# The first FFN's shared expert in two halves of the tokens, the second half after the routed experts

## The chip, the cores and the metric

The kernel runs on one core of one Trainium2 chip. The metric is the device time of one execution in microseconds (us). Before the change it is 801.03 us, the median of three runs (800.13 to 801.12). Its engines are TensorE (PE), VectorE (DVE), ScalarE (ACT), GpSimd (POOL) and SyncE (SP, which only issues DMAs); each works through a queue of its own in program order, and semaphores tie the queues together.

## The reference, cut to what matters

Four blocks follow each other on x, which has 4 batches of 256 tokens of 128 numbers (1024 tokens):

```
x = x + attention0(ctx, layernorm(x))      # 16 heads, 512 + 256 keys
x = x + ffn0(layernorm(x))                 # 32 experts, 4 for each token
x = x + attention1(layernorm(x), ctx, ctx) # one head, relu in place of softmax
x = x + ffn1(layernorm(x))                 # 32 small experts, 8 for each token

# ffn0, h = layernorm(x):
shared = (silu(h @ sg) * (h @ su)) @ sd    # 128 -> 256 -> 128, every token
routed = sum over a token's 4 experts of gate * expert(h)   # places limited to 160 for each expert
ffn0   = shared + routed
```

The change touches `shared` of ffn0 alone. What is computed stays the same.

## The kernel before, in words

All is float32, but for a few helpers. Tokens lie in eight tiles of 128 (`x_tok`, `h_tok`), the transposed normalized tokens in `hT` (128 x 1024, so a half of the tokens is 512 columns).

Each engine has its program written out by hand, in one order. After the first attention (L803) the order is this.

*Routing.* VectorE works out the scores, the top four experts, and from TensorE's position matmuls (L833) the slot of each pair of token and expert. The destinations are ready at L1575.

*Scatter.* GpSimd issues 32 indirect DMAs (L534, one for each tile and choice) that store the tokens' rows into the slots in DRAM. SyncE waits for all of them, then loads the first eight experts' slots (L351).

*The shared expert.* `shared_up(v)` (L818) multiplies one block of 128 hidden columns with one half of the tokens, for gate and up: two matmuls of 512 columns. ScalarE's `shared_silu(v)` (L1211) takes the Silu of the one and VectorE multiplies it with the other (L1581) into `hsT`. Two of the four steps come ahead of the position matmuls, two behind. Then TensorE computes the second attention's keys and values (L846 to L853), whose end SyncE also waits for before it loads the down weights of the first eight experts (L346, into the tile that held the context). Then come 16 down matmuls (L860) into two banks, and VectorE adds each bank to `x_tok` (L1586). TensorE waits for both additions ahead of the experts.

*Experts.* TensorE turns an expert's 160 slots (L877), multiplies up (L888) and down (L898); ScalarE copies and takes the Silu (L1237, L1243), VectorE multiplies and copies out (L1596, L1605), SyncE loads weights and slots and stores the results (L357).

*Gather.* When all results are stored, GpSimd issues 32 indirect gathers (L543), four for each tile. Between them, at fixed places, stand `ln_pow` steps (L496, L497), which turn a block's variance into the reciprocal root for a layernorm: behind gather 10 and gather 18 (counted from 0) for the second attention's blocks 0 and 1, behind 27 and 30 for the second FFN's. VectorE's `combine_tile(i)` (L1622) waits for tile i's four gathers and adds them to `x_tok`, weighted by the gate. A block is two tiles: statistics (L1489, L1492), `ln_pow` on GpSimd, normalization (L1338), transposes on TensorE (L947), copy on ScalarE (L1205), queries (L918, L1257), scores (L928, L1265), mask (L1635), weighted sum (L938), addition (L1641), and the same again for the router of the second FFN (L953, L961, L1648).

*Second FFN.* It goes by the two halves of the tokens. The first half starts at `up1(0)` (L994, L999) as soon as the blocks 0 and 1 are transposed, while VectorE still chooses its experts; blocks 2 and 3 of the second attention are worked in between the first half's units.

Of the kernel before, what the change touches and what calls it, by code (L numbers as in the profile page):

```python
# [15 lines left out]
def build(nc, A, out):  # L16
    f32, bf16, u8, u32 = mybir.dt.float32, mybir.dt.bfloat16, mybir.dt.uint8, mybir.dt.uint32
    ALU = mybir.AluOpType
    ACT = mybir.ActivationFunctionType
    AX = mybir.AxisListType  # L20

    P = 128
    NB, S, D = A["x"].shape
    SC = A["ctx_1024"].shape[1]
    XT = NB * S // P
# [15 lines left out]
    HT = HID // P  # L41
# [9 lines left out]
    with ctx:  # L51
# [36 lines left out]
        x_tok = sb("x_tok", [P, XT, D])  # L88
# [10 lines left out]
        w_sh0 = sb("w_sh0", [D, 2, HID])  # L99
        w_shd0 = sb("w_shd0", [P, HT, D])  # L100
# [58 lines left out]
        sg_t = [ff0[:, p, :] for p in range(2)]  # L159
        hsT = ctx_tok[:, :, :].rearrange("p t d -> p (t d)").rearrange("p (j n) -> p j n", j=HT)  # L160
# [30 lines left out]
        HALF = XT // 2  # L191
# [16 lines left out]
        PS = ctx.enter_context(nc.psum_tensor("PS", [P, 8, 512], f32))  # L208
# [376 lines left out]
        def _(pe):  # L585
# [229 lines left out]

            def shared_up(v):  # L818
                j, half = v // 2, v % 2
                if v >= 2:  # L820
                    pe.wait_ge(sh_mul, v - 1)
                for a in range(2):
                    last = t.matmul(PS[:, 2 + 2 * a + v % 2, :], w_sh0[:, a, j * P:(j + 1) * P],
                                    hT[:, half * 512:(half + 1) * 512], start=True, stop=True)
                last.then_inc(sh_filled, 1)

            shared_up(0)
            shared_up(1)
# [4 lines left out]
                    last = t.matmul(PS[:, 7, i * NE:(i + 1) * NE], earlier[:, :] if j == i else ones_b[:, :],  # L833
                                    sel_b[:, j, :], start=(j == 0), stop=(j == i))
            last.then_inc(pos_ready, 1)
            shared_up(2)
            shared_up(3)

            pe.wait_ge(ld_k1, 48)
            pe.wait_ge(ld_bc, 64)  # L840
            for f in range(8):
# [11 lines left out]
                        last = t.matmul(PS[:, bank, cols], ones_f[0:1, :], bv_b[0:1, :],  # L853
                                        start=False, stop=True, skip_group_check=True)
                last.then_inc(kv1_filled, 1)
            pe.wait_ge(sh_mul, 4)
            pe.wait_ge(kv1_kept, 8)
            for i in range(XT):
                for j in range(HT):
                    last = t.matmul(PS[:, i // 4, (i % 4) * P:(i % 4 + 1) * P], hsT[:, j, i * P:(i + 1) * P],  # L860
                                    w_shd0[:, j, :], start=(j == 0), stop=(j == HT - 1))
                if i % 4 == 3:
                    last.then_inc(sh_down, 1)


            pe.wait_ge(sh_added, 2)

            def expert(e, k, up, down, turn_in=True):

# [51 lines left out]
            def scores1(b):  # L921
                pe.wait_ge(qp_ready, b + 1)
                if b:
                    pe.wait_ge(s2_relu, 2 * b)
                for c in range(2):
                    for kt in range(2):
                        col = b * SC + (2 * c + kt) * P
                        last = t.matmul(PS[:, 5 + c, kt * S:(kt + 1) * S], kpT[:, col:col + P],  # L928
                                        qpT[:, b * S:(b + 1) * S], start=True, stop=True)
                    last.then_inc(s2_filled, 1)  # L930

            def weigh1(b):
                pe.wait_ge(s2_masked, 2 * b + 2)
                if b > 1:
                    pe.wait_ge(logits_ready, b)
                for qt in range(QT):
                    for kt in range(CTB):
                        last = t.matmul(PS[:, B1_BANK[b], qt * D:(qt + 1) * D], lg[b % 2][:, kt, qt * P:(qt + 1) * P],  # L938
                                        vp[:, b * CTB + kt, :], start=(kt == 0), stop=(kt == CTB - 1))
                last.then_inc(o2_filled, 1)  # L940

            def turn1(b):
                pe.wait_ge(ln_norm[1], QT * (b + 1))
                if b:
                    pe.wait_ge(qp_ready, b)
                for i in range(QT):
                    last = t.transpose(PS[:, 4, i * P:(i + 1) * P], h_tok[:, QT * b + i, :], ident[:, :])  # L947
                last.then_inc(ln_T[1], 1)

            def turn2(b):  # L950
                pe.wait_ge(ln_norm[2], QT * (b + 1))
                for i in range(QT):
                    last = t.transpose(PS[:, B1_BANK[b], (QT + i) * P:(QT + i + 1) * P], h_tok[:, QT * b + i, :], ident[:, :])  # L953
                last.then_inc(ln_T[2], 1)
# [26 lines left out]
            def up1(v):  # L981

                h, u = divmod(v, UNITS)
                cols = hT[:, h * 512:(h + 1) * 512]
                if u == 0:
                    rows, w_gate, w_up = I2, w_sh1[:, 0, :], w_sh1[:, 1, :]
                    pe.wait_ge(ln_evac[2], 2 * h + 2)
                else:
                    rows = P
                    w_gate, w_up = (f_w[u - 1][:, a, :, :].rearrange("d e i -> d (e i)") for a in range(2))  # L990
                    pe.wait_ge(w_slot[u - 1], NE // RING * 48 + 48)
                if v:
                    pe.wait_ge(f_silu, v)
                t.matmul(PS[0:rows, 0, :], w_gate, cols, start=True, stop=True).then_inc(f_filled, 1)  # L994
                if u == 1:
                    pe.wait_ge(f_h, v)
                elif v:
                    pe.wait_ge(f_gated, n_gated(v - 1))
                t.matmul(PS[0:rows, 1, :], w_up, cols, start=True, stop=True).then_inc(f_filled, 1)  # L999
# [22 lines left out]
            turn1(0)  # L1022
            queries1(0)
            scores1(0)
            turn1(1)
            queries1(1)
            scores1(1)
            weigh1(0)
            weigh1(1)
            turn2(0)  # L1030
            route1(0)
            turn2(1)
# [41 lines left out]
        def _(act):  # L1074
# [128 lines left out]
            def keep_hT(k, b, src):  # L1203
                act.wait_ge(ln_T[k], b + 1)
                s_.activation(hT[:, S * b:S * (b + 1)], src, ACT.Copy).then_inc(ln_evac[k], 1)  # L1205
# [2 lines left out]
            for b in range(NB):  # L1208
                keep_hT(0, b, PS[:, b % 2, 0:S])

            def shared_silu(v):  # L1211
                act.wait_ge(sh_filled, v + 1)
                if v >= 2:
                    act.wait_ge(sh_mul, v - 1)
                s_.activation(sg_t[v % 2][:, :], PS[:, 2 + v % 2, :], ACT.Silu).then_inc(sh_silu, 1)

            shared_silu(0)
            shared_silu(1)
            act.wait_ge(top_ready, 1)
            s_.activation(gate[:, :, :], gate[:, :, :], ACT.Exp).then_inc(gexp_done, 1)  # L1220
            shared_silu(2)
            shared_silu(3)
            for f in range(8):
                act.wait_ge(kv1_filled, f + 1)
                src = PS[:, f % 2, :]
# [34 lines left out]
            def relu_scores1(b):  # L1260
                for c in range(2):
                    act.wait_ge(s2_filled, 2 * b + c + 1)
                    if b >= 2:
                        act.wait_ge(o2_filled, b - 1)
                    s_.activation(lg[b % 2][:, 2 * c:2 * c + 2, :], PS[:, 5 + c, :].rearrange("p (k q) -> p k q", k=2),  # L1265
                                  ACT.Relu, scale=float(D) ** -0.5).then_inc(s2_relu, 1)
# [24 lines left out]
            keep_hT(1, 0, PS[:, 4, 0:S])  # L1291
            keep_queries1(0)
            relu_scores1(0)
            keep_hT(1, 1, PS[:, 4, 0:S])
            keep_queries1(1)
            relu_scores1(1)
# [30 lines left out]
        def _(dve):  # L1327
# [158 lines left out]
            def stats(k, b):  # L1486
                tiles = range(QT * b, QT * (b + 1))
                for i in tiles:
                    last = v_.bn_stats(st[:, i, :], x_tok[:, i, :])  # L1489
                link(last)  # L1490
                for i in tiles:
                    v_.bn_aggr(mv[:, i, :], st[:, i, :]).then_inc(ln_stats[k], 1)  # L1492
# [82 lines left out]
            v_.tensor_scalar(dest_in[:, :, :], posk[:, :, :], 1e6, None, ALU.add).then_inc(dest_ready, 1)  # L1575
            link(v_.tensor_tensor(gate[:, :, :], gate[:, :, :], keep[:, :, :], ALU.mult))

            for v in range(4):
                j, half = v // 2, v % 2
                dve.wait_ge(sh_silu, v + 1)  # L1580
                v_.tensor_tensor(hsT[:, j, half * 512:(half + 1) * 512], sg_t[v % 2][:, :], PS[:, 4 + v % 2, :],  # L1581
                                 ALU.mult).then_inc(sh_mul, 1)
            for i in range(2):
                dve.wait_ge(sh_down, i + 1)
                rows = x_tok[:, 4 * i:4 * i + 4, :]
                v_.tensor_tensor(rows, rows, PS[:, i, :].rearrange("p (t d) -> p t d", t=4), ALU.add) \  # L1586
                    .then_inc(sh_added, 1)


            def expert(e, k, up, down):  # L1590
# [22 lines left out]
                    expert(e0 + k, k, True, True)  # L1613
            expert(NE, 0, True, True)
            expert(NE + 1, 1, False, True)
            dve.wait_ge(sh_added, 2)

            def combine_tile(i):

                dve.wait_ge(gathered[i], 16 * K0)  # L1620
                for k in range(K0):
                    link(v_.scalar_tensor_tensor(x_tok[:, i, :], yg[:, i, k, :], gate[:, i, k:k + 1],  # L1622
                                                 x_tok[:, i, :], ALU.mult, ALU.add))

            def combine(b):

                for i in range(QT * b, QT * (b + 1)):
                    combine_tile(i)
# [81 lines left out]
            combine(0)  # L1710
            stats(1, 0)
            layernorm(1, 0)
            combine(1)
            stats(1, 1)
            add_mask(0)
            layernorm(1, 1)
# [3 lines left out]
            layernorm(2, 0)  # L1720
            attended1(1)
            stats(2, 1)
            combine_tile(4)
            layernorm(2, 1)
            logits(0)
# [48 lines left out]
```

## Time and profile before

| what | value |
|---|---|
| median of three runs | 801.03 us (800.13 to 801.12) |
| the profiled execution: time, span | 800.3 us, 798.4 us |
| TensorE matmul busy | 673.0 us, 84% of the span |
| VectorE, ScalarE, GpSimd busy | 61%, 44%, 49% |
| indirect stores into the slots | 32, from 503.86 to 543.74 us |
| the experts, first transpose to last store | 548.0 to 622.1 us |
| indirect gathers | 32, from 623.0 to 670.5 us |

The profile is of one execution; times are in us from the start of its span. A row of the timeline or of the chain of waits begins with start and duration. In the timeline a bracket at the end holds the idle time of the engine ahead of the row and what ended it. A matmul in float32 appears as two records. The granted clock of TensorE is a share of 2.4 GHz, so 0.50 is its lower level, 1.2 GHz.

### The profile page before, as it was taken

What the parts mean: (1) busy time and instruction counts of PE and PEld (TensorE: products, weight loads), DVE (VectorE), ACT (ScalarE), POOL (GpSimd) and SP (SyncE); (2) the same over time, 40 slices, a digit from 0 to 9 for tenths busy, and PEclk for the clock granted to TensorE, in tenths of its full rate; (3) what the DMA queues carried; (4) which work ended last, traced back from release to release, by engine and by line L of the source; (5) the groups of instructions that cost most, each with busy time, mean ns of one, the idle gap of its engine ahead of it and who ended that gap; (6) DMA issues with size and microseconds to landing.
All of it is one profiled execution on the core that took longest, in us unless ns stands there. A gap on an engine that the chain in (4) does not pass through costs nothing.

```text
span 798.4 us, 13389 instructions
## 1 busy us (share of the span) xinstructions
PE 673.0 (84%) x4935; PEld 502.7 (63%) x4935; DVE 489.1 (61%) x859; ACT 349.6 (44%) x671; POOL 387.6 (49%) x402
## 2 busy tenths in 40 slices
PE   1668999999999999999998883795999054999897
PEld 1446767777677777777766581475999033666564
DVE  6636888788887888878788658301334235544654
ACT  1335757667675666756666302201333012233221
POOL 4356676766767666676766135572000676041000
PEclk9559999999999999999999996757999657899999
DMA  8800000000000000000000014123773630000000
GB/s 270 237 1 2 1 2 1 2 1 2 1 2 1 2 1 1 2 1 1 2 1 1 2 36 123 35 73 84 208 211 78 153 91 27 1 1 1 10 5 14
DMA packets 55770, 33.65 MB, mean 42 GB/s; under 512 B 13825, under 2 KB 54264, under 8 KB 55578
## 3 DMA queue, kind: packets, MB, share of 16 engines
q1 hardware_dynamic: 51722, 28.53, 12.7%
q0 software_dynamic: 2048, 3.28, 1.5%
q10 hardware_dynamic: 1936, 0.99, 0.5%
q8 instruction: 40, 0.66, 0.3%
q14 instruction: 24, 0.20, 0.1%
HBM read 25.83 MB, written 7.86 MB: 42 GB/s over the span
## 4 chain that ended last, share of the span: by engine, by line
PE 67%; POOL 8%; DVE 8%; ACT 8%; issue 6%; DMA 3%; SPq 0%; POOLq 0%; DVEq 0%; ACTq 0%
PE PS L734 11%; PE PS L719 10%; PE PS L632 9%; PE PS L888 4%; ACT pT L1163 4%; PE PS L1007 4%; PE PS L667 4%; PE PS L994 3%; PE PS L712 3%; PE PS L999 3%; PE PS L898 3%; POOL slots_in L534 3%; PE PS L684 3%; ACT v_cur L1172 2%; POOL oT L543 2%
## 5 line engine op out<-in xcount | busy, mean ns | idle before, releaser
L1446 DVE TENSOR_REDUCE negm<-PS 128x1 bf16<-128x768 f32 x128 | 116.4, 952 | 28.6 <-PE PS L684 28.6
L632 PEld LDWEIGHTS PS<-w_qkv,actT 128*128 128x128 f32 x896 | 109.3, 198 | 24.1 <-issue 24.1
L632 PE MATMUL PS<-w_qkv,actT 128*128 128x128 f32 x896 | 121.4, 289 | 2.9 <-DVE actT L1401 2.9
L464 POOL TENSOR_TENSOR rk<-ssm,neg_half 128x8 f32<-128x8 f32 x64 | 106.2, 1660 | 5.3
L719 PE MATMUL PS<-kqT 64*128 64x256 f32 x768 | 99.5, 379 | 0.0
L734 PE MATMUL PS<-pT,v_cur 128*64 128x256 f32 x768 | 90.0, 383 | 0.6 <-issue 0.6
L1161 ACT ACTIVATE pT<-PS,mask_bias 128x512 f32<-128x512 f32 x128 | 80.8, 684 | 16.4 <-PE PS L719 16.4
L1163 ACT ACTIVATE pT<-PS 128x512 f32<-128x512 f32 x64 | 34.7, 594 | 108.3 <-PE PS L719 108.3
L719 PEld LDWEIGHTS PS<-kqT 64*128 64x128 f32 x768 | 74.3, 190 | 9.5
L462 POOL TENSOR_SCALAR ssm<-ss 128x8 f32<-128x8 f32 x64 | 16.2, 253 | 128.3 <-DVE ss L1436 125.7
L543 POOL DMA_INDIRECT oT<-slots_out,dest_out x32 | 32.9, 1029 | 87.3 <-DMA slots_out<-actT 78.3
L734 PEld LDWEIGHTS PS<-pT,v_cur 128*64 128x64 f32 x768 | 52.6, 137 | 33.4 <-issue 10.6
L467 POOL TENSOR_TENSOR kn<-kq_raw,rk 128x512 f32<-128x512 f32 x64 | 66.9, 1046 | 5.0
L1413 DVE CAST kqTb<-kqT 128x1024 bf16<-128x1024 f32 x32 | 37.8, 1181 | 48.5 <-ACT kqT L1148 48.5
L1454 DVE RECIPROCAL rcT<-PS 128x256 f32<-128x256 f32 x32 | 55.9, 1748 | 7.2 <-PE PS L738 7.2
L1436 DVE TENSOR_REDUCE ss<-kq_sq 128x8 f32<-128x512 f32 x64 | 43.5, 681 | 14.8 <-ACT kq_sq L1136 13.0
L1289 ACT ACTIVATE w_qkv<-PS,vec 128x512 f32<-128x512 f32 (+1 forms) x34 | 23.4, 687 | 58.6 <-PE PS L994 58.6
L1129 ACT ACTIVATE kq_raw<-PS 128x512 f32<-128x512 f32 x64 | 38.2, 598 | 16.3 <-PE PS L632 16.3
L477 POOL TENSOR_TENSOR p_sum<-pT 128x512 f32<-128x512 f32 x32 | 40.9, 1277 | 9.2 <-ACT pT L1161 9.2
L1694 DVE SCALAR_TENSOR_TENSOR w_qkv<-PS,vec,w_qkv 128x512 f32<-128x512 f32 (+1 forms) x34 | 25.4, 747 | 32.0 <-PE PS L999 25.4
L480 POOL TENSOR_TENSOR p_sum<-p_sum,pT 128x512 f32<-128x512 f32 x32 | 41.0, 1280 | 5.9 <-ACT pT L1161 1.6
L1596 DVE TENSOR_TENSOR actT<-actT,PS 128x320 f32<-128x320 f32 x32 | 15.6, 487 | 44.8 <-ACT actT L1243 44.8
(241 smaller groups left out, 1232.8 us busy)
## 6 DMA issues: line engine op xcount, KB each, us to landing
slots_in<-zero_row SPq DMA_DIRECT2D x1, 2560.0 KB, 11.3
w_qkv<-slots_in SPq DMA_DIRECT2D x32, 80.0 KB, 2.2
slots_out<-actT SPq DMA_DIRECT2D x32, 80.0 KB, 1.9
w_g<-in_L_ffn_wg SPq DMA_DIRECT2D x16, 128.0 KB, 2.8
w_u<-in_L_ffn_wu SPq DMA_DIRECT2D x16, 128.0 KB, 2.9
oT<-in_L_ffn_wg SPq DMA_DIRECT2D x16, 128.0 KB, 2.5
oT<-in_L_ffn_wu SPq DMA_DIRECT2D x16, 128.0 KB, 2.5
pT<-in_L_ffn_wd SPq DMA_DIRECT2D x16, 128.0 KB, 3.0
```

The source lines that it names most:

```text
L464: link(g.tensor_tensor(rk[:, 8 * j:8 * j + 8], ssm[:, 8 * j:8 * j + 8], neg_half[:, 0:8], ALU.pow))
L467: g.tensor_tensor(kn[:, 4 * j:4 * j + 4, :].rearrange("p t (h d) -> p t h d", h=2), kq_raw[:, 4 * j:4 * j + 4, :].rearrange("p t (h d) -> ...
L480: g.tensor_tensor(acc, acc, pT[:, (6 * m + 2) % P_RING, :, :], ALU.add).then_inc(pool_added, 1)
L543: g.indirect_dma_start(out=yg[:, t, k, :], out_offset=None, in_=slots_out[:, :], in_offset=bass.IndirectOffsetOnAxis(ap=dest_out[:, t, k:k ...
L632: last = t.matmul(PS[:, bank, i * P:(i + 1) * P], actT[:, m // HP, tile_i * P:(tile_i + 1) * P], w_qkv[:, a, cols], start=True, stop=True)
L719: last = t.matmul(PS[:, E_BANK + h, c * S:(c + 1) * S], kqT[m % 2][rows, col:col + P], kqT[m % 2][rows, NKEY:NKEY + S], start=False, stop= ...
L734: t.matmul(PS[h * DH:(h + 1) * DH, O_BANK, 0:S], v_cur[m % 2][:, c, h, :], pT[:, (6 * m + c) % P_RING, h, :], start=(c == 0), stop=(c == K ...
L1161: ins = s_.activation(pT[:, (6 * m + tile_i) % P_RING, :, :], src, ACT.Exp, bias=mask_bias[:, col:col + 1])
L1163: ins = s_.activation(pT[:, (6 * m + tile_i) % P_RING, :, :], src, ACT.Exp)
L1436: v_.tensor_reduce(ss[:, 8 * j:8 * j + 8], kq_sq[:, 4 * j:4 * j + 4, :].rearrange("p t (h d) -> p (t h) d", h=2), AX.X, ALU.add) \
L1446: v_.tensor_reduce(negm[:, i, h:h + 1], PS[:, M_BANK + 2 * h:M_BANK + 2 * h + 2, 0:NKEY // 2], AX.XY, ALU.max, negate=True).then_inc(m_rea ...
L1454: v_.reciprocal(rcT[:, :], PS[:, O_BANK, S:2 * S]).then_inc(rc_done, 1)
```

## The change

The steps of the shared expert are renumbered: steps 0 and 1 are the two hidden blocks of the early half of the tokens, steps 2 and 3 those of the late half. The early half stays where the shared expert was: both ups ahead of the position matmuls, and the down matmuls of its four tiles (into bank 0) behind the keys and values. TensorE and VectorE wait for its addition ahead of the experts and the gather.

The late half moves behind the experts. TensorE computes its ups behind the scores of the second attention's block 0, into banks 0 to 3, and its down matmuls behind the weighted sum of block 1. ScalarE takes both Silu behind the relu of block 0's scores. VectorE does both multiplies between the combination of tile 2 and that of tile 3, and the addition ahead of the combination of tile 4. The first matmul of the second FFN waits for that addition too, for it writes bank 0.

```diff
-            def shared_up(v):
-                j, half = v // 2, v % 2
-                if v >= 2:
-                    pe.wait_ge(sh_mul, v - 1)
+            def shared_up(k):
+                half, j = divmod(k, HT)
+                banks = ((2, 4), (3, 5), (0, 1), (2, 3))[k]
...
+            def shared_down(half, bank):
+                pe.wait_ge(sh_mul, HT * (half + 1))
+                for q in range(HALF):
+                    i = HALF * half + q
+                    for j in range(HT):
+                        last = t.matmul(PS[:, bank, q * P:(q + 1) * P], hsT[:, j, i * P:(i + 1) * P],
+                                        w_shd0[:, j, :], start=(j == 0), stop=(j == HT - 1))
+                last.then_inc(sh_down, 1)
...
             last.then_inc(pos_ready, 1)
-            shared_up(2)
-            shared_up(3)
...
-            pe.wait_ge(sh_mul, 4)
             pe.wait_ge(kv1_kept, 8)
...
-            pe.wait_ge(sh_added, 2)
+            shared_down(0, 0)
+            pe.wait_ge(sh_added, 1)
...
+                else:
+                    pe.wait_ge(sh_added, 2)
                 t.matmul(PS[0:rows, 0, :], w_gate, cols, start=True, stop=True).then_inc(f_filled, 1)
...
             scores1(0)
+            shared_up(2)
+            shared_up(3)
             turn1(1)
             queries1(1)
             scores1(1)
             weigh1(0)
             weigh1(1)
+            shared_down(1, 0)
             turn2(0)
...
             act.wait_ge(top_ready, 1)
             s_.activation(gate[:, :, :], gate[:, :, :], ACT.Exp).then_inc(gexp_done, 1)
-            shared_silu(2)
-            shared_silu(3)
...
             relu_scores1(0)
+            shared_silu(2)
+            shared_silu(3)
             keep_hT(1, 1, PS[:, 4, 0:S])
...
+            shared_gated(0)
+            shared_gated(1)
+            shared_add(0)
...
-            combine(1)
+            combine_tile(2)
+            shared_gated(2)
+            shared_gated(3)
+            combine_tile(3)
             stats(1, 1)
...
             stats(2, 1)
+            shared_add(1)
+            dve.wait_ge(sh_added, 2)
             combine_tile(4)
```

`shared_gated(k)` waits for `shared_silu(k)` and multiplies (512 columns); `shared_add(half)` waits for that half's down matmuls and adds a bank (512 columns) to four tiles of `x_tok`.

## Rows read from the trace of the kernel before

**Rows 1.** The page, busy time of each engine: us, share of the span, instructions.
```profile
PE 673.0 (84%) x4935; PEld 502.7 (63%) x4935; DVE 489.1 (61%) x859; ACT 349.6 (44%) x671; POOL 387.6 (49%) x402
```

**Rows 2.** Timeline, 543 to 549: the last indirect store, the first expert's transposes.
```profile
543.74 0.97 POOL L534 DMA_INDIRECT slots_in<-h_tok,dest_in  x1 [0.30 <-issue]
...
548.01 1.04 PE L877 MATMUL PS<-ident,w_qkv 80*128 80x80 f32 x4 [8.53 <-DMA w_qkv<-slots_in]
```

**Rows 3.** Timeline, 503 to 541: the shared expert under the scatter.
```profile
503.75 5.62 PE L823 MATMUL PS<-hT,w_sh 128*128 128x512 f32 x8 [4.51 <-DVE ctx_tok L1581]
...
510.04 0.69 DVE L1581 TENSOR_TENSOR ctx_tok<-ff,PS 128x512 f32<-128x512 f32 x1 [1.15 <-ACT ff L1215]
...
532.47 3.97 SPq L346 DMA_DIRECT2D ctxT<-in_L_ffn_wd  x8
...
533.22 6.26 PE L860 MATMUL PS<-w_shd,ctx_tok 128*128 128x128 f32 x32 [0.78 <-ACT vp L1229]
...
539.52 0.69 DVE L1586 TENSOR_TENSOR x_tok<-x_tok,PS 128x512 f32<-128x512 f32 x1 [1.82 <-PE PS L860]
```

**Rows 4.** Timeline, 549 to 552: ScalarE at the experts' start.
```profile
549.09 0.30 ACT L1237 ACTIVATE actT<-PS 128x160 f32<-128x160 f32 x1 [0.23 <-PE PS L877]
...
551.45 0.44 ACT L1243 ACTIVATE actT<-PS 128x320 f32<-128x320 f32 x1 [2.06 <-PE PS L888]
```

**Rows 5.** Timeline, ScalarE: loads of its table.
```profile
485.67 1.28 ACT L1220 ACT_TABLE_LOAD   x1
...
494.69 0.23 ACT L1220 ACTIVATE gate<-gate 128x32 f32<-128x32 f32 x1 [7.74 <-DVE gate L1547]
...
672.97 1.28 ACT L1289 ACT_TABLE_LOAD   x1
674.28 0.68 ACT L1289 ACTIVATE w_qkv<-PS,vec 64x512 f32<-64x512 f32 x1
```

**Rows 6.** Chain of waits, 647 to 686: start, us, engine, what, line.
```profile
647.04 0.36 DVE x_tok L1622
...
669.39 0.61 DVE h_tok L1338 x2
...
681.00 1.81 PE PS L994 x2
682.82 1.71 PE PS L999 x2
684.52 1.40 PE PS L1007 x8
```

**Rows 7.** Timeline, 642 to 673.
```profile
642.27 3.78 PE L928 MATMUL PS<-actT,kpT 128*128 128x256 f32 x8 [0.57 <-ACT actT L1257]
...
649.45 0.57 POOL L496 TENSOR_SCALAR ve<-mv 128x2 f32<-128x2 f32 x1 [0.36 <-DVE mv L1492]
...
658.10 3.73 PE L938 MATMUL PS<-vp,actT 128*128 128x128 f32 x32
...
664.86 0.69 PE L953 MATMUL PS<-ident,h_tok 128*128 128x128 f32 x2 [3.03 <-DVE h_tok L1338]
...
665.86 1.48 DVE L1622 SCALAR_TENSOR_TENSOR x_tok<-oT,gate,x_tok 128x128 f32<-128x128 f32 x4
...
671.31 1.04 PE L961 MATMUL PS<-w_r,hT 128*128 128x32 f32 x4 [0.56 <-ACT hT L1205]
```

**Rows 8.** Windows: length, then busy time of PE, PEld, DVE, ACT, POOL; granted clock; DMA.
```profile
504.00:508.00 4.00, 4.00 (x6) 1.68 (x7) 0.29 (x1) 1.49 (x2) 3.09 (x4) 0.54 0.10 33
...
548.00:552.00 4.00, 3.98 (x16) 3.62 (x17) 0.09 (x1) 1.16 (x4) 0.00 (x0) 0.50 0.44 122
552.00:556.00 4.00, 4.00 (x36) 4.00 (x35) 1.54 (x4) 1.26 (x4) 0.00 (x0) 1.00 0.27 62
...
644.00:646.00 2.00, 2.00 (x5) 1.06 (x4) 0.00 (x0) 0.60 (x1) 1.51 (x2) 0.50 0.72 176
...
684.00:686.00 2.00, 2.00 (x12) 1.55 (x12) 0.75 (x1) 0.00 (x0) 0.00 (x0) 0.71 0.00 0
```

More of the change, by code:

```diff
@@ L814, in _ @@
             route(NB - 1)
-            def shared_up(v):
-                j, half = v // 2, v % 2
-                if v >= 2:
-                    pe.wait_ge(sh_mul, v - 1)
+            def shared_up(k):
+                half, j = divmod(k, HT)
+                banks = ((2, 4), (3, 5), (0, 1), (2, 3))[k]
                 for a in range(2):
-                    last = t.matmul(PS[:, 2 + 2 * a + v % 2, :], w_sh0[:, a, j * P:(j + 1) * P],
+                    last = t.matmul(PS[:, banks[a], :], w_sh0[:, a, j * P:(j + 1) * P],
                                     hT[:, half * 512:(half + 1) * 512], start=True, stop=True)
                 last.then_inc(sh_filled, 1)
+            def shared_down(half, bank):
[6 more added lines that the diff above has]
+                last.then_inc(sh_down, 1)
             shared_up(0)
@@ L855, in _ @@
                 last.then_inc(kv1_filled, 1)
-            pe.wait_ge(sh_mul, 4)
             pe.wait_ge(kv1_kept, 8)
[L858 to L863, printed above, removed]
-            pe.wait_ge(sh_added, 2)
+            shared_down(0, 0)
+            pe.wait_ge(sh_added, 1)
             def expert(e, k, up, down, turn_in=True):
@@ L1209, in _, with shared_silu @@
                 keep_hT(0, b, PS[:, b % 2, 0:S])
[L1211 to L1215, printed above, removed]
+            def shared_silu(k):
+                act.wait_ge(sh_filled, k + 1)
+                if k >= 2:
+                    act.wait_ge(sh_mul, k - 1)
+                s_.activation(sg_t[k % 2][:, :], PS[:, (2, 3, 0, 2)[k], :], ACT.Silu).then_inc(sh_silu, 1)
             shared_silu(0)
@@ L1576, in _, with shared_gated, shared_add @@
             link(v_.tensor_tensor(gate[:, :, :], gate[:, :, :], keep[:, :, :], ALU.mult))
[L1578 to L1581, printed above, removed]
+            def shared_gated(k):
+                half, j = divmod(k, HT)
+                dve.wait_ge(sh_silu, k + 1)
+                v_.tensor_tensor(hsT[:, j, half * 512:(half + 1) * 512], sg_t[k % 2][:, :], PS[:, (4, 5, 1, 3)[k], :],
                                  ALU.mult).then_inc(sh_mul, 1)
[L1583 to L1586, printed above, removed]
+            def shared_add(half):
+                dve.wait_ge(sh_down, half + 1)
+                rows = x_tok[:, HALF * half:HALF * (half + 1), :]
+                v_.tensor_tensor(rows, rows, PS[:, 0, :].rearrange("p (t d) -> p t d", t=HALF), ALU.add) \
                     .then_inc(sh_added, 1)
+            shared_gated(0)
+            shared_gated(1)
+            shared_add(0)
             def expert(e, k, up, down):
@@ L1615, in _ @@
             expert(NE + 1, 1, False, True)
-            dve.wait_ge(sh_added, 2)
+            dve.wait_ge(sh_added, 1)
             def combine_tile(i):
```

## The prediction

> **What bounds the kernel now.** I read the page first, then the chain of waits from the end of the first attention onward, then the timeline and the windows of two stretches. The page says TensorE is busy 84% of the span [rows 1], but that is an average over stages, and neither stretch that this change touches is bound by TensorE. In the first, the chain runs through GpSimd: 32 indirect stores of tokens into the expert slots, the last issued at 543.74, then its landing, the load of the slots, and only then TensorE at 548.01 [rows 2]. In the second, GpSimd issues the 32 indirect gathers of the experts' results, and the chain alternates between them and the row statistics that GpSimd computes at fixed places among them. It works its queue in order: at 649.45 the `ln_pow` step behind gather 18 had already waited 0.36 us for VectorE's variance [rows 7], and gather 19 cannot issue before it is done. TensorE, ScalarE and VectorE have much idle time in both stretches. So work removed from the first is worth what it holds up there, and work added to the second costs what it makes GpSimd, or the last step of the chain, wait.
>
> **What is removed from the scatter's time.** Two shared ups (4 matmuls of 512 columns), two Silu on ScalarE, two multiplies on VectorE, 8 of the 16 down matmuls and one of two additions. Before, they lie under the scatter: the second pair of ups runs from 503.75, the down step from 533.22, and VectorE adds the last half from 539.52 to 540.21 [rows 3]. The experts' first transpose waits for the slots until 548.01 [rows 2]. That is 7.8 us of slack already, and more slack is worth nothing: gain 0. A loss is excluded as well, since all that stays starts no later than before. The second attention's keys and values move up behind the position matmuls; their end is also what SyncE waits for ahead of eight down-weight loads, from 532.47 on [rows 3]. These come earlier, still ahead of the same wait for the scatter: 0. TensorE idles longer ahead of the experts, but the granted clock was 0.50 (1.2 GHz) in their first 4 us anyway and 1.00 behind [rows 8]; if it rises a microsecond sooner or later, half of that is won or lost: 0, ends -0.5 and +0.5.
>
> **ScalarE's table.** Between the gate's exponential and the experts the old order has a Silu, and with it a table load under the scatter. In the new one the first Silu behind the exponential is that of the first expert, so one load of 1.28 us [rows 5] moves there. The load for L1220 ran at 485.67 while its own activation waited until 494.69 [rows 5], so I expect the moved one right behind the second copy of turned tokens, which ends at 549.09 + 0.30 = 549.39. It would be done at 550.67; the Silu is first wanted at 551.45 [rows 4]. The first expert's matmuls hide it: 0; without that cover up to 1.28.
> The Trainium skill (ScalarE: Activation LUTs, "What ACT_TABLE_LOAD costs") gives 1.28 us for the load and about 1.38 us of drain for every switch. By its 2.66 us the load would end at 552.05, 0.6 us late. The trace shows no drain behind the load: the one at 672.97 ends at 674.25 and its Silu starts at 674.28 [rows 5].
>
> **What is added to the gather's time, and the wait.** VectorE's queue becomes: combine tile 2, shared multiply 2, shared multiply 3, combine tile 3. Before, tile 3 started at 647.04 [rows 6], as soon as its last gather had landed. Now it stands behind two multiplies, and these behind TensorE and ScalarE.
> TensorE comes to the two ups when block 0's scores end, at 642.27 + 3.78 = 646.05 [rows 7]. One matmul of 512 columns costs 1.71 us at the low clock [rows 6], so four cost 6.84, and 3.42 at the full clock, twice as fast. All full they end at 649.47, all low at 652.89. In between: the clock was still 0.50 in 644 to 646. In three stretches of steady work that began at the low clock it rose 3.9 us behind the start (503.75; a mean of 0.54 in 504 to 508 puts the rise at 507.7), 4.0 (548.01; 0.50 to 552, then 1.00) and 4.2 (681.00; 0.71 in 684 to 686 puts it at 685.2) [rows 2, 3, 6, 8]. I take the latest, as an estimate: 642.27 + 4.2 = 646.47. So 0.42 us run at half speed, worth 0.21, and the other 3.21 at full: end 649.68.
> Behind the last up come its Silu and multiply. In the old place the second up ended at 503.75 + 5.62 = 509.37 and its multiply at 510.04 + 0.69 = 510.73 [rows 3]: 1.36 us, and 0.04 to the next VectorE instruction. Tile 3 thus starts at 649.68 + 1.40 = 651.08 instead of 647.04, **4.04 us late**. The ends are 3.83 (full clock throughout) and 7.25 (low throughout).
> Who waits: behind tile 3 on VectorE stand the statistics of block 1; for these waits the `ln_pow` behind gather 18 [rows 7]; behind it on GpSimd stand gathers 19 to 31 and the `ln_pow` steps behind 27 and 30, the last of which releases VectorE's normalization at 669.39 [rows 6], the router's matmuls at 671.31 [rows 7] and the second FFN. GpSimd waited there before, so nothing swallows the delay, and both branches behind the statistics start later together: the 4.04 us pass whole.
>
> **The rest of it.** The half down step, 8 matmuls of 128 columns, follows block 1's weighted sum, which ends at 658.10 + 3.73 = 661.83 [rows 7]. Half of the old 6.26 us [rows 3] is 3.13, at a mostly low clock; by the 16 such matmuls in 3.73 at the full one it is 1.87. So it ends at 663.7 to 664.96 in old times, and the next transpose ran at 664.86 [rows 7]: 0, at worst 0.1. The half addition, 0.69 us [rows 3], goes ahead of tile 4 on VectorE, which ran from 665.86 to 667.34 [rows 7]; VectorE's next step on the chain is at 669.39, so 2.05 us of idle time cover it: 0, and 0.74 if that cover fails. The second FFN's first matmul waits for that addition, done near 666.7, over 4 us before it is reached: 0. The Silu steps lie inside the 1.36 us counted. Nothing is added on GpSimd or SyncE.
>
> **Sum.** The profiled execution took 800.3 with a span of 798.4; 800.3 + 0 + 0 + 4.04 + 0 = 804.34. The median of the three timed runs is 801.03, 0.73 above it, so in those terms the forecast is **805.1 us**.
>
> **Rivals.**
> (a) *The clock does not rise during the two ups.* The delay is then 7.25 and the time 801.03 + 7.25 = 808.3. For it: in this stretch the clock stayed at 0.50 until 646 although TensorE had been busy since 642.27. Against: none of the three stretches took longer than 4.2 us, and the ups follow the scores without a gap. Chance 14%.
> (b) *The added work keeps TensorE's clock up and pays for itself: not slower.* The half down step closes part of the gap between 661.83 and 664.86. If the clock then held at full into the second FFN, the chain's pieces of block 1's transposes (0.69, as block 0's), the router (1.04), and the matmuls at 681.00, 682.82 and 684.52 (4.92) would halve [rows 6, 7]: 6.65 / 2 = 3.3 us back, 801.8. It decides from 2.5 us given back, where less than 0.2% is left. Against it: the pauses behind 665 are set by GpSimd's and VectorE's statistics, not by TensorE, and stay as long. Chance 6%.
> (c) *The table load is not hidden.* If it is issued only when the first expert's ups are done, at 551.45, all experts come 1.28 us later: 806.4. It costs from the point where the load starts later than 551.45 - 1.28 = 550.17, and by the forecast it has only 0.78 us to spare. Against it: L1220's load went ahead of its activation's wait. Chance 6%. By the drain that the Trainium skill adds (same page and section) it would be 805.7.
> (d) *The change frees the experts' start.* Had they waited for the shared expert, taking out the pair of ups would start them up to 5.62 us sooner [rows 3]: 805.1 - 5.6 = 799.5. The chain shows them on the slots' load, 7.8 us behind the last of the shared work. Chance 4%.
>
> **How the numbers follow.** The forecast has 70%; its own range is 804.3 (full clock at once, experts 0.5 sooner) to 806.4 (addition and table partly bare). The range takes in (a)'s time and cases of (b) that give back 2 us: 803.0 to 808.4. About 0.2%, 1.6 us, can be told from no change here. Slower: the forecast, (a) and (c), 90%, and 2% for cases of (b) that give back less than 2.5: 92%. Same: the rest of (b) and a part of (d), 5%. Faster: the rest of (d), 3%.
>
> **What would show it.** On VectorE: tile 3's combination starts 3.8 to 4.5 us behind the landing of its last gather, right behind the second shared multiply. On GpSimd: idle for some 4.4 us ahead of the `ln_pow` behind gather 18, against 0.36. The first slot load and the first expert come at the same times as before and the experts take as long; the second FFN's first matmul comes some 4 us later. I am wrong if tile 3 starts on time, if gather 19 issues on time although tile 3 is late, or if the stretch ahead of the experts becomes shorter.

## The result: 805.03 us, slower, as forecast

| | before | changed |
|---|---|---|
| median of seven runs each | 800.98 us (799.03 to 801.84) | 805.03 us (803.35 to 807.94) |
| ratio to the kernel before, 95% interval | | 1.0054 (1.0033 to 1.0074) |
| profiled execution: time, span | 800.3, 798.4 us | 803.35, 801.5 us |

The page of the changed kernel shows no engine busier or idler than before; compare the line with [rows 1].
```profile
PE 672.9 (84%) x4935; PEld 502.3 (63%) x4935; DVE 489.0 (61%) x859; ACT 349.8 (44%) x671; POOL 387.9 (48%) x402
```

**The scatter and the experts' start.** Timeline of the changed kernel, 527 to 552. VectorE's last shared work is over at 528.47, not at 540.21 [rows 3]; the last store and the first transposes come 0.42 and 0.53 us sooner [rows 2], as does the first store (503.44, before at 503.86). ScalarE's table load has come between the second copy and the first Silu [rows 4, 5].
```profile
527.78 0.69 DVE L1591 TENSOR_TENSOR x_tok<-x_tok,PS 128x512 f32<-128x512 f32 x1 [23.90 <-PE PS L831]
...
543.32 0.97 POOL L534 DMA_INDIRECT slots_in<-h_tok,dest_in  x1 [0.30 <-issue]
...
547.48 1.16 PE L876 MATMUL PS<-ident,w_qkv 80*128 80x80 f32 x4 [19.74 <-DMA w_qkv<-slots_in]
...
549.00 1.28 ACT L1245 ACT_TABLE_LOAD   x1
...
550.91 0.44 ACT L1245 ACTIVATE actT<-PS 128x320 f32<-128x320 f32 x1 [0.63 <-PE PS L887]
```

**Tile 3.** Timeline of the changed kernel, 640 to 655. The rows are block 0's scores, the four matmuls of the ups, the second Silu and the second multiply, tile 3 and its neighbours, and GpSimd's `ln_pow` behind gather 18 with 5.04 us of idle time ahead of it, where it had 0.36 [rows 7].
```profile
640.96 3.78 PE L927 MATMUL PS<-actT,kpT 128*128 128x256 f32 x8 [0.56 <-ACT actT L1259]
...
644.54 4.66 PE L822 MATMUL PS<-hT,w_sh 128*128 128x512 f32 x8
...
649.23 0.60 ACT L1219 ACTIVATE ff<-PS 128x512 f32<-128x512 f32 x1 [1.12 <-PE PS L822]
649.86 0.69 DVE L1585 TENSOR_TENSOR ctx_tok<-ff,PS 128x512 f32<-128x512 f32 x1 [0.96 <-ACT ff L1219]
650.47 1.51 DVE L1631 SCALAR_TENSOR_TENSOR x_tok<-oT,gate,x_tok 128x128 f32<-128x128 f32 x4
...
652.87 0.57 POOL L496 TENSOR_SCALAR ve<-mv 128x2 f32<-128x2 f32 x1 [5.04 <-DVE mv L1496]
```
Windows of the same stretch (columns as in rows 8): the granted clock is at its lower level until within 646 to 648.
```profile
644.00:646.00 2.00, 2.00 (x4) 1.03 (x4) 0.00 (x0) 0.60 (x1) 1.47 (x2) 0.50 0.79 174
646.00:648.00 2.00, 2.00 (x5) 0.91 (x4) 0.00 (x0) 0.49 (x1) 1.52 (x2) 0.84 0.32 92
```

**The late down step and addition.** Timeline of the changed kernel, 666 to 674: the down matmuls end at 668.22, and TensorE still waits 0.34 us for its next input; behind the addition and tile 4 VectorE still waits 1.29 us for GpSimd.
```profile
666.27 1.95 PE L831 MATMUL PS<-w_shd,ctx_tok 128*128 128x128 f32 x16
...
668.56 0.44 PE L952 MATMUL PS<-ident,h_tok 128*128 128x128 f32 x2 [0.34 <-DVE h_tok L1342]
...
669.56 0.65 DVE L1591 TENSOR_TENSOR x_tok<-x_tok,PS 128x512 f32<-128x512 f32 x1
...
670.25 1.51 DVE L1631 SCALAR_TENSOR_TENSOR x_tok<-oT,gate,x_tok 128x128 f32<-128x128 f32 x4
...
673.05 0.60 DVE L1342 TENSOR_SCALAR h_tok<-x_tok,mv,rstd 128x128 f32<-128x128 f32 x2 [1.29 <-POOL rstd L497]
```

**Where the time went.** The span between landmarks of the profiled executions, in us. Each number is the difference of two starts in the timelines, the last one up to the span's end: first indirect store, first transposes of the experts, first gather, `ln_pow` behind gather 18, first matmul of the second FFN, first matmul of its second unit, end of the span. The kernels e1 to e11 are those of the experiments.

| kernel | store to transposes | experts | gather to ln_pow | to 2nd FFN | to unit 1 | to the end |
|---|---|---|---|---|---|---|
| before | 44.15 | 75.00 | 26.44 | 22.82 | 8.53 | 117.60 |
| changed | 44.04 | 74.26 | **31.13** | 23.06 | 8.52 | 117.05 |
| e1 tile 3 first | 43.87 | 75.21 | 26.96 | 22.61 | 8.53 | 117.16 |
| e2 late half at once | 44.02 | 75.13 | 26.20 | 23.02 | 8.52 | 117.69 |
| e3 late half left out | 43.99 | 75.14 | 26.34 | 22.85 | 8.53 | 117.64 |
| e4 ups longer | 44.14 | 74.31 | **34.44** | 22.96 | 8.52 | 117.05 |
| e5 ln_pow earlier | 44.01 | 76.37 | 25.98 | 21.23 | 8.52 | **121.44** |
| e6 both | 44.02 | 77.23 | 26.04 | 20.46 | 8.53 | 117.65 |
| e7 down, add moved | 43.98 | 76.05 | 26.52 | 23.07 | 8.52 | 117.06 |
| e8 warm ups | 44.05 | 77.83 | 29.91 | 23.06 | 8.52 | **121.31** |
| e9 clock held | 44.12 | 75.04 | 26.47 | 22.26 | 8.59 | 115.50 |
| e10 all three | 44.18 | 75.36 | 26.21 | 19.41 | 8.34 | 115.47 |
| e11 without the split | 44.09 | 75.55 | 26.35 | 19.56 | 8.33 | 115.47 |

Between the kernel before and the changed one a single column moves by more than a microsecond: +4.69 from the first gather to the `ln_pow` behind gather 18. The other stretches from the first store on add up to -1.17, and the stretch ahead of it to -0.42 (first store at 503.44, before at 503.86).

### The profile page after: what moved, and what is told of

It reads as the page before. It is cut to its first block, busy times and chain, and to the rows that moved or that the text cites. A ratio compares the mean times of both kernels' runs of the same rounds, so it can differ in the third digit from the quotient of the medians.

```text
span 801.5 us, 13391 instructions
## 1 busy us (share of the span) xinstructions
PE 672.9 (84%) x4935; PEld 502.3 (63%) x4935; DVE 489.0 (61%) x859; ACT 349.8 (44%) x671; POOL 387.9 (48%) x402
## 4 chain that ended last, share of the span: by engine, by line
PE 68%; POOL 8%; DVE 8%; ACT 8%; issue 5%; DMA 2%; POOLq 0%; SPq 0%; DVEq 0%; ACTq 0%
PE PS L734 11%; PE PS L719 10%; PE PS L632 9%; PE PS L887 5%; ACT pT L1167 4%; PE PS L667 4%; PE PS L1008 4%; PE PS L995 3%; PE PS L712 3%; PE PS L897 3%; PE PS L1000 3%; POOL slots_in L534 3%; PE PS L684 3%; ACT v_cur L1176 2%; PE PS L803 2%
## 5 line engine op out<-in xcount | busy, mean ns | idle before, releaser
L719 PEld LDWEIGHTS PS<-kqT 64*128 64x128 f32 x768 | 74.3, 190 | 9.5
```

Source lines behind the costliest of these rows:

```text
L719: last = t.matmul(PS[:, E_BANK + h, c * S:(c + 1) * S], kqT[m % 2][rows, col:col + P], kqT[m % 2][rows, NKEY:NKEY + S], start=False, stop= ...
```

## The experiments

Ratios are to the kernel before, run on the same chip beside them, with 95% intervals. Each kernel has 6 to 12 times, the kernel before 11 to 30 beside them. A ratio can differ a little from the quotient of the two medians.

**e1, tile 3 first.** The change with the two multiplies moved behind block 1's normalization, on VectorE alone:
```diff
-            combine_tile(2)
-            shared_gated(2)
-            shared_gated(3)
-            combine_tile(3)
+            combine(1)
...
             layernorm(1, 1)
+            shared_gated(2)
+            shared_gated(3)
             add_mask(1)
```


> The changed kernel with one reorder on VectorE: the two multiplies of the late half come behind the normalization of block 1 (in a stretch where VectorE waited 5.75 us for the scores), so tile 3's combination and its statistics no longer stand behind them. TensorE's ups, ScalarE's Silu, the late down step and the late addition stay where the change put them. Theory (the whole cost is tile 3 waiting behind the multiplies): the ln_pow behind gather 18 idles about 0.4 us instead of 5.04, and the time is that of the kernel before, 801.0 (800.2 to 801.8). Rival (the work added to TensorE and ScalarE in the gather's time, or the moved table load, costs by itself): 803 to 805. Rival (the shorter shared expert under the scatter is worth something that the wait hid, as the profile's 0.85 us shorter experts could suggest): 799.5 to 800.

Measured: 799.87 us, ratio 1.0005 (0.9987 to 1.0024). The whole loss is gone (the interval is 1.5 us to either side), with all the added work on TensorE, ScalarE and VectorE still there. In e1's timeline tile 3 starts on its landing, ahead of the first late Silu, and `ln_pow` waits 0.78 us.
```profile
645.19 1.51 DVE L1631 SCALAR_TENSOR_TENSOR x_tok<-oT,gate,x_tok 128x128 f32<-128x128 f32 x4 [3.15 <-DMA oT<-slots_out,dest_out]
...
647.60 0.57 POOL L496 TENSOR_SCALAR ve<-mv 128x2 f32<-128x2 f32 x1 [0.78 <-DVE mv L1496]
...
649.83 1.28 DVE L1585 TENSOR_TENSOR ctx_tok<-ff,PS 128x512 f32<-128x512 f32 x2
```

**e2, the late half at once.** Everything of the late half at the start of the gather:
```diff
+            shared_up(2)          # TensorE, ahead of turn1(0)
+            shared_up(3)
+            shared_down(1, 0)
...
+            shared_silu(2)        # ScalarE, ahead of keep_hT(1, 0)
+            shared_silu(3)
...
+            shared_gated(2)       # VectorE, ahead of tile 0
+            shared_gated(3)
+            combine_tile(0)
+            shared_add(1)
+            combine_tile(1)
```


> The changed kernel with the whole late half at the very start of the gather: TensorE's two ups and the down step ahead of block 0's transposes (TensorE idled 19.5 us there), both Silu first on ScalarE, both multiplies ahead of tile 0's combination (VectorE idled 9.7 us there) and the addition between tiles 0 and 1. Theory: all of it lies in time in which these engines wait for gathers, so the time is the kernel's before, 801.0 (800.2 to 801.8). Ups at the low clock take 6.84 us, and tile 0 may start up to 0.5 us late without holding gather 11. Rival (this work costs wherever it stands in the gather's time): 802.5 or more.

Measured: 800.05 us, ratio 1.0001 (0.9982 to 1.0020). No cost there either, within 1.6 us. In e2's timeline the ups take 3.67 us, for TensorE comes from the experts at the full clock; the addition is done 2.6 us before tile 1's gathers land.
```profile
620.17 3.67 PE L822 MATMUL PS<-hT,w_sh 128*128 128x512 f32 x8 [0.60 <-DVE actT L1614]
...
631.31 0.69 DVE L1591 TENSOR_TENSOR x_tok<-x_tok,PS 128x512 f32<-128x512 f32 x1
634.62 1.51 DVE L1631 SCALAR_TENSOR_TENSOR x_tok<-oT,gate,x_tok 128x128 f32<-128x128 f32 x4 [2.63 <-DMA oT<-slots_out,dest_out]
```

**e3, the late half left out.** The changed kernel without `shared_up(2)`, `shared_up(3)` and everything that uses them. It leaves out the shared expert's part for half of the tokens, so it prices time alone.

> The changed kernel without the late half of the shared expert at all: its ups, Silu, multiplies, down step and addition are left out, so half of the tokens lack the shared expert's part. It prices the removal from the scatter's time alone. Theory (the scatter's stores set the experts' start, the shared expert under them is free): 801.0 (800.2 to 801.8), as the kernel before. Rival (part of the shared expert's time was on the path): up to 5.6 us less, 795.4 to 800.

Measured: 800.68 us, ratio 1.0000 (0.9986 to 1.0014). Even without the work, nothing is gained: what the change takes from under the scatter is worth nothing, within 1.1 us. This answers rival (d) as well.

**e4, the ups longer.** In the changed kernel, the fourth up step's two matmuls three times:
```diff
-                for a in range(2):
+                for a in (0, 1) * (3 if k == 3 else 1):
```


> The changed kernel with the fourth up step's two matmuls of 512 columns issued three times: 4 matmuls more on TensorE ahead of the last Silu and multiply, at the full clock 0.86 us each. Theory (every microsecond by which the last multiply is late passes whole to gather 19 and to the end): 805.0 + 3.4 = 808.4 (807.4 to 809.8). Rival (the cost is the placement of work on TensorE in general but the gathers swallow a part of the wait): 805 to 806.5. Rival (the cost of the change lies elsewhere, in the table load or in the late addition): 805.0, no change.

Measured: 808.14 us, ratio 1.0108 (1.0081 to 1.0135). That is 0.0054 above the changed kernel's ratio, 4.3 us, with intervals of about 2 us to either side of both; the profiles are sharper. In e4's timeline the ups take 8.00 us, 3.34 more than 4.66, and `ln_pow` waits 8.44; the stretch to it grew by 34.44 - 31.13 = 3.31 us and no later stretch took any of it back.
```profile
644.59 8.00 PE L822 MATMUL PS<-hT,w_sh 128*128 128x512 f32 x16
...
656.27 0.57 POOL L496 TENSOR_SCALAR ve<-mv 128x2 f32<-128x2 f32 x1 [8.44 <-DVE mv L1496]
```

**e5, ln_pow earlier,** on the kernel before:
```diff
-                if i == 10:
+                if i == 11:
                     ln_pow(1, 0)
...
-                if i == 27:
+                if i == 26:
                     ln_pow(2, 0)
-                if i == 30:
+                if i == 28:
                     ln_pow(2, 1)
```


> The kernel before, with only the places of three of GpSimd's steps between the gathers changed: ln_pow(1, 0) behind gather 11 in place of 10 (it waited 0.41 us there), ln_pow(2, 0) behind 26 in place of 27 and ln_pow(2, 1) behind 28 in place of 30 (their variances had been ready 1.8 and 2.2 us earlier). Theory (the chain to the second FFN runs through GpSimd's queue, so a gather that stands ahead of a ready ln_pow costs its 1.30 us): the normalization of block 1 for the second FFN comes 2.6 to 3.4 us earlier, the time falls by as much: 797 to 798.2. Rival (VectorE's combination of tile 4, which stands ahead of that normalization, or the later steps of the second FFN take it back): 800 to 801.

Measured: 800.13 us, ratio 0.9994 (0.9977 to 1.0011): a miss, no gain that can be measured. The stretch that it aims at did shrink, from 22.82 to 21.23, less than expected because VectorE's variance now came late at the first of the two places, by 0.82 us. The profiled execution is the longest of the twelve, 802.78. Its last stretch was 3.84 us longer; the windows show TensorE's clock low until within 690 to 700. The twelve times fall into six from 797.06 to 799.19 and six from 801.08 to 802.78, on average 3.8 us apart. So the earlier places may gain what was forecast wherever the clock does not rise so late; without a profile from the lower six this stays open.
```profile
663.15 0.22 POOL L496 TENSOR_SCALAR ve<-mv 128x2 f32<-128x2 f32 x1 [0.82 <-DVE mv L1492]
```
```profile
680.00:690.00 10.00, 10.00 (x25) 5.69 (x24) 2.76 (x6) 1.68 (x3) 0.00 (x0) 0.50 0.01 2
690.00:700.00 10.00, 10.00 (x48) 7.17 (x47) 5.56 (x13) 2.70 (x5) 0.00 (x0) 0.90 0.00 1
```

**e6, at once and ln_pow:** e2 with e5's three places of `ln_pow`.

> The changed kernel with the late half at the start of the gather (as in the second kernel of the first study) and the three places of ln_pow of the kernel above. Theory: the late half is free there and worth nothing where it was taken out, so only the places count: 797 to 798.2, equal to the kernel above within its noise. Rival (with the late half out of the scatter's time the two gains add up, or the early addition delays tile 1 and ln_pow(1, 0)): a microsecond below or above that kernel.

Measured: 801.85 us, ratio 1.0003 (0.9977 to 1.0029): a miss too. Not told apart from e5 or from the kernel before; its stretch to the second FFN is 2.36 us shorter than before, its experts 2.2 us longer.

**e7, down and addition moved,** on the kernel before; ups, Silu and multiplies stay under the scatter:
```diff
             weigh1(1)
+            shared_down(1, 0)
             turn2(0)
...
+            shared_add(1)
+            dve.wait_ge(sh_added, 2)
             combine_tile(4)
```


> The kernel before with only the late half's down matmuls and addition moved, to the places of the change (behind block 1's weighted sum on TensorE, ahead of tile 4 on VectorE); all four ups, Silu and multiplies stay under the scatter. Theory (only the multiplies ahead of tile 3 cost; the addition lies in 2 us of idle time of VectorE): 801.0, as the kernel before (800.2 to 801.8). Rival (the late addition or the down step holds the chain to the second FFN): +0.7 or more, 801.7 to 803.

Measured: 800.13 us, ratio 0.9994 (0.9976 to 1.0012). These two parts of the change cost nothing, within 1.5 us. In e7's timeline tile 4 ends at 669.55 and the normalization behind it waits for GpSimd.
```profile
667.35 0.66 DVE L1591 TENSOR_TENSOR x_tok<-x_tok,PS 128x512 f32<-128x512 f32 x1
668.04 1.51 DVE L1628 SCALAR_TENSOR_TENSOR x_tok<-oT,gate,x_tok 128x128 f32<-128x128 f32 x4
670.84 0.60 DVE L1343 TENSOR_SCALAR h_tok<-x_tok,mv,rstd 128x128 f32<-128x128 f32 x2 [1.29 <-POOL rstd L497]
```

**e8, warm ups,** on the changed kernel:
```diff
+            for _ in range(18):
+                t.matmul(PS[:, 1, :], w_sh0[:, 0, 0:P], hT[:, 512:1024], start=True, stop=True)
             turn1(0)
```


> The changed kernel with 18 idle matmuls of 512 columns on TensorE ahead of block 0's transposes (into bank 1, which the third up step overwrites), about 15.5 us of work at the full clock in the 19 us in which TensorE waited. They change no value. Theory (the wait for the last multiply was 0.8 us longer than forecast because TensorE's clock stayed low through the scores and 1.9 us of the ups): the granted clock is 1.00 at the scores and the ups, scores 1.9 us shorter, ups 3.4 instead of 4.5, tile 3 some 2.9 us earlier than in the changed kernel, time 802.1 (801.2 to 803.2). Rival (the clock falls in the short pauses between the fillers' end and the scores, or the fillers run late at the low clock): 805, or more. Rival (tile 3's lateness is not set by TensorE): 805.

Measured: 806.75 us, ratio 1.0072 (1.0044 to 1.0099), not faster than the changed kernel: a miss. The windows of e8 show why the scores stayed slow. TensorE was done with the idle matmuls at 636.77, its clock fell within 640 to 642, and it rose again only within 646 to 648.
```profile
636.00:638.00 2.00, 0.77 (x2) 0.00 (x0) 0.29 (x1) 0.00 (x0) 1.66 (x2) 1.00 0.79 188
638.00:640.00 2.00, 0.00 (x0) 0.00 (x0) 1.82 (x8) 0.00 (x0) 1.40 (x2) 1.00 0.73 173
640.00:642.00 2.00, 0.14 (x1) 0.14 (x2) 0.63 (x3) 0.00 (x0) 1.60 (x3) 0.76 0.70 165
...
646.00:648.00 2.00, 2.00 (x7) 1.59 (x6) 0.00 (x0) 0.60 (x1) 1.46 (x2) 0.53 0.79 180
```
That rise stood earlier against the work than in the changed kernel, so all of the ups ran at the full clock, in 3.60 us instead of 4.66, and the stretch to `ln_pow` shrank by 1.22 us to 29.91. So the clock does set the size of the wait. What the stretch gave was lost in this execution further on: 4.26 us in the last column (121.31, the clock at a mean of 0.55 in 690 to 700) and 3.57 us in the experts (77.83). It took 810.14, near the longest of its seven, which run from 802.72 to 810.36. Whether the idle matmuls have a part in either loss was not tried.

**e9, clock held,** on the kernel before:
```diff
+            def keep_busy(n):
+                for _ in range(n):
+                    t.matmul(PS[:, 2, :], w_kqv1[:, 0, :], hT[:, 512:1024], start=True, stop=True)
+            keep_busy(3)
             turn2(0)
             route1(0)
+            keep_busy(3)
             turn2(1)
...
                 if v == 0:
+                    keep_busy(5)
                     turn_weights(0)
```


> The kernel before with 11 idle matmuls of 512 columns on TensorE (into bank 2, overwritten later; no value changes): 3 behind block 1's weighted sum, 3 behind the router of block 0, 5 behind the first unit's ups of the second FFN, all in stretches in which TensorE waited 2.9 to 3.5 us. It tests the prediction's rival (b): work added here holds TensorE's clock up and gives time back. Theory of (b): the clock stays at 1.00 from about 658 to the end, the chain's pieces from block 1's transposes to the first unit's down step halve, 3.3 us back: 797.0 (796 to 798.2), more where an execution had its clock low up to 700. Rival (the clock falls anyway, or a filler stands ahead of work that the chain needs, up to 0.9 us each): 800.3 to 803.

Measured: 798.30 us, ratio 0.9958 (0.9940 to 0.9977), by the ratio 3.4 us less than before (1.8 to 4.8). Some 10 us of idle work (2.74, 2.82 and 4.56 in e9's timeline), put where TensorE waits, makes the kernel faster. Windows of e9: the clock was at its full level from 658 to 670, fell, and was back within 674 to 676, ahead of the second unit. In the kernel before the second unit began at the low clock, which rose only within 684 to 686 [rows 8].
```profile
672.00:674.00 2.00, 2.00 (x4) 0.37 (x2) 1.84 (x8) 1.94 (x2) 0.26 (x2) 0.50 0.00 0
674.00:676.00 2.00, 2.00 (x5) 0.74 (x5) 1.83 (x10) 0.00 (x0) 1.89 (x3) 0.90 0.00 0
...
684.00:686.00 2.00, 2.00 (x10) 1.18 (x9) 1.89 (x5) 0.69 (x1) 0.00 (x0) 1.00 0.00 0
```
The profiled pair shows 2.57 us of the gain from the first gather on: 2.10 behind the second unit's start and 0.56 ahead of the second FFN, with the two other stretches 0.09 longer.

**e10, all three:** e2 with e5's three places and e9's idle matmuls, of which there are 1, 2 and 5 here.

> The candidate version: the changed kernel with the late half at the start of the gather, the three ln_pow steps at their earlier places, and 8 such idle matmuls (1, 2 and 5, since the pauses are shorter). In the profiles the earlier places took 1.6 and 2.4 us out of the stretch between the ln_pow behind gather 18 and the second FFN, though no difference in the time could be measured. If they count and the clock is held: 795 to 797.5. If only the clock counts: 797 to 798. If neither: 800.3 or more.

Measured: 796.22 us, ratio 0.9931 (0.9906 to 0.9956). It beats both kernels. In e10's timeline the second unit's first matmul takes half the 2.02 us that it takes at the low clock, and the windows are at the full clock.
```profile
677.83 1.08 PE L995 MATMUL PS<-hT,w_g 128*128 128x512 f32 x2
```
```profile
664.00:672.00 8.00, 6.32 (x22) 2.92 (x23) 5.37 (x23) 3.89 (x6) 5.90 (x7) 1.00 0.14 38
672.00:680.00 8.00, 6.97 (x24) 2.96 (x23) 5.81 (x28) 2.30 (x4) 2.56 (x4) 1.00 0.02 5
```

**e11, without the split:** the kernel before with e5's places and e10's idle matmuls.

> The kernel before with the three earlier places of ln_pow and the 8 idle matmuls of the candidate, but with the whole shared expert left under the scatter. It tells whether the split is worth anything in the best version. Theory (the late half is free in either place): the candidate's ratio to the kernel before, 0.993 (0.991 to 0.996), some 796 to 798. Rival (taking the late half out from under the scatter does help once the gather's stretch is short): about 1 us above the candidate or more, ratio 0.995 or higher.

Measured: 795.15 us, ratio 0.9933 (0.9918 to 0.9948), the same as e10. In the best version too, splitting the shared expert is worth nothing that can be measured. This is the version to keep.

## Why the prediction was right, point by point

*The scatter's time is worth 0.* Right, shown by e3, and by e1 and e2, in which the work is moved and the time is that of the kernel before.

*The table load is hidden.* Right: it ran from 549.00 to 550.28, right behind the second copy, and the first Silu started at 550.91, released by TensorE. So rival (c) did not come. With the drain of the Trainium skill (ScalarE: Activation LUTs, "What ACT_TABLE_LOAD costs") the first Silu could not have started before 549.00 + 2.66 = 551.66, an estimate from that section's 2.66 us; the trace does not agree.

*Tile 3 is late and its delay passes whole.* The mechanism was right: e1 takes it away and the loss goes; e4 makes the ups 3.34 us longer and 3.31 arrive at `ln_pow`. The stretch behind it is nearly the same in both (23.06 and 22.96), so gathers 19 to 31 swallow none of the delay.

*Its size was off by 0.65 us:* 4.04 forecast, 4.69 measured. So `ln_pow` waited 5.04 us and not the 4.4 that the prediction named as a sign, and tile 3 came 4.7 us late, beyond the 3.8 to 4.5. The mis-sized term is the four matmuls, put at 3.63 us and measured 4.46 in the chain of waits of the changed kernel:
```profile
640.96 3.78 PE PS L927 x8
644.75 4.46 PE PS L822 x8
649.23 0.61 ACT ff L1219
```
I let the clock rise 4.2 us behind the start of the scores; by the mean of 0.84 in 646 to 648 it rose at 646.64, 5.7 us behind their start at 640.96. In e1 the same matmuls took 4.17 us, in e8 3.60: this term moves with the moment of the rise. What sets that moment stays open. The tail of Silu and multiply was 1.26 instead of 1.40. Rival (a), a low clock throughout, was seen in no profile. The two longest times, 807.59 and 807.94, would fit its 808.3, but they do not speak for it: e1, whose ups are not on the chain, also has times 4 us above its median (803.83, 803.97), and so has the kernel before (up to 805.55).

*The rest is 0.* No cost in either part, shown by e7. The addition left 1.29 us of its cover; the down step ran at the full clock in 1.95 us and ended 0.34 us before the next transposes. But the down step seems to give something back, and the forecast had that only as rival (b). In the changed kernel the granted clock rose at 687.6, 2.9 us behind the second unit's start at 684.66 in the chain of waits; before, it was 4.2 us behind (685.2 and 681.00).
```profile
684.00:686.00 2.00, 2.00 (x6) 1.23 (x7) 0.60 (x1) 0.85 (x2) 0.00 (x0) 0.50 0.04 8
686.00:688.00 2.00, 2.00 (x4) 0.44 (x2) 0.00 (x0) 0.69 (x1) 0.00 (x0) 0.60 0.00 0
```
The last stretch follows: it is 117.05 to 117.16 in the four profiles with the down step in its new place (changed, e1, e4, e7) and 117.60 to 117.69 in four without it (before, e2, e3, e6), some 0.5 us more. In e5 and e8, one of either kind, the clock rose much later and hid this. It is one execution of each kernel, and why the rise comes sooner stays open.

*The sum.* 804.34 was forecast against the profiled execution and 803.35 came, because its other stretches were 1.6 us shorter in all. Of these, 0.55 in the last stretch go with the late down step, as above. The rest is not the change's: the experts' stretch, 0.74 of it, lay between 74.3 and 77.8 in executions whose experts run the same instructions, and e1, e2 and e3, which lighten the scatter like the change does, had 75.1 to 75.2. The medians differ by 805.03 - 800.98 = 4.05 us, and 805.1 was forecast. The mechanism earned a hit within a microsecond; that it came within a tenth is luck, for the ups were put 0.83 us too short, and what shortened the other stretches was not in the sum. (By its own terms the low end of the forecast's range is 804.4, not 804.3.)

*Rival (b) was near the price and mostly wrong about who pays.* Idle matmuls that bring the clock back sooner give 3.4 us by the ratio and 2.57 in the profiles (e9), against 3.3 reckoned. But the late down step holds the clock only over block 0's second transposes (0.44 us) and router (0.60), which are not on the chain. The chain's matmuls from 673.71 on ran at the low clock, as before, until the rise at 687.6. What came back is the half microsecond above.

## What to carry to other kernels

Ask of a moved step not only whether its engine is idle there, but what stands behind it in that engine's queue and whether its inputs are ready then: 1.4 us of VectorE work cost 4.7 because it waited for two other engines with a tile behind it that fed GpSimd's gathers. Behind block 1's normalization (e1), or some 25 us earlier (e2), the same work cost nothing that could be measured. Work under a stretch that another queue sets, here GpSimd's indirect stores, was already free, so taking it out could gain nothing. And where TensorE waits ahead of a chain of its own matmuls, a few idle ones are worth a try: here they gave 3.4 us, more than any move of the late half. Their place matters: in e8 they ended 5.1 us ahead of the next transposes, and the clock had fallen by then.

## What the runs showed that was not expected

The granted clock's late rise may be a large part of the scatter between runs. Where the profiles show the clock low into 690 to 700, the last stretch is 3.8 us longer (e5) and 4.3 us longer (e8, against the changed kernel). With the clock at its full level throughout 664 to 680, the times lie within 2.2 us (e10, 795.15 to 797.31, eight of them) and 1.1 us (e11, 794.75 to 795.88, six), while the kernel before spread over 3.9 us or more beside them. This is not shown, though: e9 spreads over 3.8 us, and e3, with no idle matmuls at all, over only 2.4 us in twelve.

ln_pow's earlier places could not be seen in the time alone (e5), but between e9 and e11, both with idle matmuls, the ratio goes from 0.9958 to 0.9933, some 2 us, like the 2.7 us of the stretch to the second FFN (22.26 to 19.56). The intervals overlap, so this is likely and not shown. What makes the experts' stretch vary by 3.5 us between executions stays open.
